# Moving one register read on VectorE and four value passes on TensorE inside an edge loop

### What is the reference?

```python
def _L0_gnn_ref(x, edge_index, edge_weight, Wqkv, bqkv, Wo, bo, W1, b1, g1, beta1, g2, beta2):
    ...
    bias = jnp.full((n, n), NEG, dtype=x.dtype)
    bias = bias.at[diag, diag].set(0.0)
    bias = bias.at[dst, src].set(edge_weight.astype(x.dtype))
    qkv = x @ Wqkv.T + bqkv
    ...
    scores = jnp.einsum('hnd,hmd->hnm', q, k) / np.sqrt(HEAD_DIM)
    scores = scores + bias[None, :, :]
    attn = jax.nn.softmax(scores, axis=-1)
    out = jnp.einsum('hnm,hmd->hnd', attn, v)
    ...
edge_index = jnp.stack([src, dst])
x = _layernorm(x + _L0_gnn_ref(x, edge_index, edge_weight, ...), axis=-1)
x = _layernorm(x + _L1_gnn_ref(x, L1_gnn_wc, L1_gnn_wn, L1_gnn_bias, edge_index), axis=-1)
x = _layernorm(x + _L2_gnn_ref(x, edge_index, ...), axis=-1)
x = _layernorm(x + _L3_gnn_ref(x, edge_index, L3_gnn_W, L3_gnn_b), axis=-1)
```

### What does the change do?

The read of the next chunk's word moves from behind the `clear` of group 3 to the end of group 2, behind its weight one-hot. And the value passes of chunks 13 to 15 run behind the second group of their chunk, where `beside` has nothing left to do, that of chunk 12 behind its last group; before, the last four ran after the whole loop.

```diff
@@ vector
                         win = clear(g + q, q, base)
-                        if q == GI - 1 and c + 1 < NI:
-                            word = word_of(c + 1)
                         if q < GI - 1 or c + 1 < NI:
                             base = window_start(word, (q + 1) % GI)
                         if more:
@@
                         fold(g + q, q, win)
                         if more:
                             chunk_weight(c + 2, q)
+                        if q == GI - 2 and c + 1 < NI:
+                            word = word_of(c + 1)
@@ tensor
                         group(c * GI + q, q, c % 2, src_hot_of(c))
-                        if q == 1 and c + AHEAD < NI:
-                            beside(c + AHEAD)
-                    if c < NI - NB:
+                        if q == 1:
+                            if c + AHEAD < NI:
+                                beside(c + AHEAD)
+                            else:
+                                value_pass(c)
+                    if c + AHEAD < NI:
                         value_pass(c)
-                for c in range(NI - NB, NI):
-                    value_pass(c)
```

### What does the profiler show before the change?

The page is one execution under the profiler, slowest core; times in us unless marked ns, Lnnn a source line. Parts: engine busy times, 40 slices in busy tenths (PEclk is TensorE's granted clock), DMA queues, the critical chain, the costliest instruction groups (busy, mean ns, idle before and its releaser), DMA issues.

```text
span 502.2 us, 7056 instructions
## 1 busy us (share of the span) xinstructions
PE 449.2 (89%) x2313; PEld 265.8 (53%) x2313; DVE 310.1 (62%) x654; ACT 177.5 (35%) x353; POOL 153.2 (31%) x166
## 2 busy tenths in 40 slices
PE   5999988886889999989999998788887999999995
PEld 2532354444569995434444456655643886443442
DVE  7789999888496794794134103779998300356115
ACT  3489467643286723122101123332423231012010
POOL 5099643433500070321006300654516200012000
PEclk9999999998679999989999999989999899999998
DMA  7700000000260045630500200000004000000002
GB/s 258 282 0 1 1 3 1 1 4 2 88 250 0 3 137 199 219 116 0 148 0 0 85 0 0 1 0 1 1 1 168 1 0 0 1 0 0 0 1 84
DMA packets 13602, 25.82 MB, mean 51 GB/s; under 512 B 896, under 2 KB 1280, under 8 KB 13568
## 3 DMA queue, kind: packets, MB, share of 16 engines
q1 hardware_dynamic: 13568, 25.38, 14.5%
HBM read 24.33 MB, written 1.05 MB: 51 GB/s over the span
## 4 chain that ended last, share of the span: by engine, by line
PE 63%; DVE 27%; ACT 4%; issue 4%; DVEq 1%; DMA 0%; SPq 0%; ACTq 0%
PE ring L1240 31%; PE banks L1418 6%; PE ring L1246 4%; DVE G L1191 4%; DVE G L1185 4%; DVE G L1202 3%; PE banks L1530 3%; DVE HH L908 3%; PE ring L1530 3%; PE ring L1342 2%; PE ring L1278 2%; PE ring L1365 2%; PE ring L1514 2%; PE ring L1329 2%; DVE W_SD L938 2%
## 5 line engine op out<-in xcount | busy, mean ns | idle before, releaser
L1240 PE MATMUL ring<-G,WA 128*128 128x512 f32 x160 | 71.9, 605 | 3.1 <-ACT WA L593 2.5
L523 POOL TENSOR_TENSOR RB<-X,vec 128x512 f32<-128x512 f32 x16 | 21.1, 1324 | 151.1 <-DVE X L1082 111.8
L1240 PEld LDWEIGHTS ring<-G,WA 128*128 128x128 f32 x160 | 30.4, 194 | 39.5 <-issue 36.8
L1086 DVE TENSOR_TENSOR HH<-ring,RB 128x512 f32<-128x512 f32 x14 | 9.6, 685 | 54.7 <-PE ring L1240 54.7
L473 POOL TENSOR_TENSOR A_SD<-A_SD,HH 128x96 f32 x64 | 27.4, 428 | 45.8 <-ACT HH L647 37.8
L607 ACT ACTIVATE sd<-mv,eps 128x1 f32<-128x1 f32 x32 | 9.4, 295 | 86.9 <-DVE mv L1062 86.9
L1185 DVE TENSOR_REDUCE G<-ring 128x256 f32<-128x2048 f32 x8 | 18.3, 2292 | 30.2 <-PE ring L1514 30.0
L593 ACT ACTIVATE WA<-ring 128x512 f32<-128x512 f32 x40 | 23.2, 591 | 35.5 <-PE ring L1246 35.5
L557 POOL TENSOR_TENSOR G<-G 128x1024 f32<-128x1024 f32 x7 | 16.5, 2354 | 54.1 <-ACT G L725 35.9
L908 DVE TENSOR_REDUCE HH<-banks 128x6 f32<-128x768 f32 x32 | 28.4, 951 | 1.9 <-PE banks L1322 1.7
L1418 PE MATMUL banks<-VB,WA 128*128 128x64 f32 x256 | 29.5, 274 | 0.0
(11 more groups left out here) (210 smaller groups left out, 959.3 us busy)
## 6 DMA issues: line engine op xcount, KB each, us to landing
WA<-in_wqkv SPq DMA_DIRECT2D x2, 1024.0 KB, 8.5
WB<-in_wo SPq DMA_DIRECT2D x2, 1024.0 KB, 6.7
WC<-in_w SPq DMA_DIRECT2D x2, 1024.0 KB, 7.7
G<-in_w SPq DMA_DIRECT2D x1, 2048.0 KB, 10.9
G<-in_w SPq DMA_DIRECT2D x2, 1024.0 KB, 6.7
WA<-in_xT SPq DMA_DIRECT2D x4, 256.0 KB, 4.8
WA<-in_wqkv SPq DMA_DIRECT2D x4, 256.0 KB, 4.9
vec<-in_g SPq DMA_DIRECT2D x4, 256.0 KB, 8.6
```

The lines of the kernel that those rows point to most:

```text
L523: pool.tensor_tensor(out_, x_, vec[:, slot[vector], :], ALU.add).then_inc(resid_ready, 1)
L1240: last = nc.tensor.matmul(t[:, :], lhs(k), rhs_(k), start=(k == 0), stop=(k == n_k - 1))
```

### What were the times without the change?

| | before |
|---|---|
| median of 3 runs | 502.38 us |
| the profiled execution's own time | 503.89 us |
| its span | 502.2 us |
| busy over the span: PE, DVE, ACT, POOL | 449.2, 310.1, 177.5, 153.2 us |
| edge loop on VectorE, first clear to end of last fold | 63.20 to 133.39 us |
| loop's last part, 126 to 134 us: granted TensorE clock | 0.50 |
| the same from 134 to 136, and from 136 to 140 us | 0.90, 1.00 |
| 142 to 148 us, and from 150 us | 0.50, 1.00 |

### What happened to the run time?

Run time stayed within half a per cent, down by 0.43%.

The changed kernel took 500.23 us (median of 20 runs, 497.80 to 505.85), the kernel before 502.18 us in the same rounds (median of 20, 500.60 to 504.24). The ratio is 0.9957 with a 95% interval of 0.994 to 0.9975: 2.2 us faster (0.0043 x 502.18), with 1.3 to 3.0 us inside the interval. Disturbed runs are left out of the ratio.

The account below looks back on a forecast made before the run. The prediction took VectorE to set the edge loop's pace and TensorE the end after it. 502.4 less 1.5 (passes) less 2.2 (read), and the weight of the better case, gave 498.4 us, range 494.0 to 501.0.

Parts of the forecast that it names:

- Step one: Between edge loop and first row minimum: value passes leave the path, transposes start behind the last fold; 2.17 us saved, net 1.5.
- The deduction: At the transposes of W: about 0.6 us taken back, as dense passes no longer stand ahead to raise the clock.
- Step two: In the edge loop on VectorE: moving the word's read gains 0.1 to 0.2 us a chunk, about 2 us over 14.
- The better case: In the edge loop: the read runs on during the one-hot, all 5.5 us go, time near 495 us; chance 3 in 10.
- The way to a slower end: Last groups of the loop: half-clock value passes delay them, clock stays low into layer 0's softmax, read exposed longer; near 504 us.

### Why was the prediction right in direction and half wrong in its terms?

**The main cause.** The kernel before did four V passes (matmuls that make layer 0's V) on TensorE behind the edge loop, ahead of the transposes of W, and its trace has them at half clock: 5.4 us, so that the first matmul of the transposes started 2.60 us after the last fold. The changed kernel does the passes inside the last chunks, where TensorE would have waited, and transposes 0.08 us after the last fold. From the last fold to the first row minimum it takes 1.99 us instead of 4.04. That the passes are the cause is shown by the times: with the passes moved alone the kernel took 500.64 us (ratio 0.9966, 0.994 to 0.9992), with the read moved alone 502.24 us (ratio 1.001, 0.9986 to 1.0034), and with both 500.23 against 502.18 us (ratio 0.9957); the first two intervals overlap by 0.0006. The 2.05 us at the row minimum is about the size of the 2.2 us measured, but it comes from one pair of traces.

**What made the late passes dear** is the clock under them. With the passes done in the chunks and once more after the loop, the granted clock was 1.00 over 128 to 134 us, the four late passes took 3.5 us, the transposes' first matmul started 0.44 us after the last fold (2.60 us in the kernel before), and the first row minimum came 1.89 us after the loop. With the read moved alone, and the passes still late, the trace had full clock there too, and the row minimum came 1.88 us after the loop. So at full clock most of the late work fits under the last folds. With three of the four passes left out the clock over 120 to 128 us was 0.54, and the row minimum came 1.53 us after the loop. In these traces either is enough: nothing late, or a full clock under what is late. The kernel before had neither in its trace.

**Step one, the passes: "2.17 us saved", less 0.6 us because the dense passes would no longer raise the clock.** The mechanism was right, and both terms were near. The 2.17 us ran from the last fold to an early weight load of the transposes; their first matmul, which is what counts, came 2.60 us after the fold before and 0.08 us after it now, so order gave 2.52 us. The deduction came too: the clock fell while TensorE waited for the last folds, and from the first matmul of the transposes to the row minimum it took 1.91 us instead of 1.44, 0.47 us lost. With the passes moved alone the clock was still 1.00 there in the trace, and the stretch took 1.45 us. Together 2.05 us, where the forecast had 1.5 (2.17 less 0.6 is 1.57). What I hadn't looked at is what comes later: passes in the thin chunks kept the clock at 1.00, where it had been 0.55 over 120 to 128 us, and after the low stretch it was 0.98 over 142 to 152 us instead of 0.70. The lead over the kernel before went from 2.33 us at the first row minimum to 2.80 us at the first scaling of layer 0's output, 0.28 us of each from the loop's earlier end. No run shows that this later gain belongs to the change: with the read alone moved the stretch from the loop's end to that scaling was 1.95 us shorter than before as well (50.65 against 52.60 us), and the median time was no better.

**Step two, the read: 0.1 to 0.2 us a chunk, "about 2 us over 14 chunks".** This is the term that failed. The reason for doubting the move was right: the stretch between fold and clear was already full of the window address, 0.36 us of it, and a read there would hold the stream. The size was wrong: I had given the read some overlap with the one-hot, and it gained none, as the window address already took the time of the one-hot and the read came on top. In the first chunk the clear moved from 0.36 to 0.84 us behind the fold, and the step from clear to fold lost about the same; the chunk took 4.39 us, before 4.40. With the read moved alone the loop took 69.91 us, with the passes moved alone 69.97, against 70.19 before, so 0.2 to 0.3 us came from either edit and the read's own share is within that. With every read doubled the loop was 8.56 us longer, 0.57 us a read.

That the clear does not wait for the one-hot is seen in the trace of the change itself. It starts 0.93 us after the start of the one-hot when that takes 0.45 us (65.82 to 66.75), and 0.94 us when it takes 0.58 us (79.38 to 80.32). What it waits for is the stream: the read (its three instructions take 0.30, 0.19 and 0.02 us there), then the arithmetic of its own window. Of this the Trainium skill says, on the page Advanced Engine Details and Errata, in the section Sequencer Loop, that other engine instructions can be read and queued while a control instruction executes. In the kernel before, the next engine instruction behind the read was a one-hot that uses no value of it, and VectorE still idled 0.41 us ahead of it: for this read on VectorE the measurement decides.

**The better case, all 5.5 us gone (3 in 10),** did not come, for the same reason. **The way to a slower end,** passes at half clock that delay the last groups, did not come either: the passes ran at full clock, 1.09 us each, and the last fold ended 0.28 us earlier than before.

**The sum.** Forecast 3.7 us (the read as 2.2, where its own working had said about 2), 4.0 with the weight of the better case, so 498.4 us. That weight was too small by its own chance: 3 in 10 of the 3.7 us between 498.7 and 495 is 1.1 us, which would have given 497.6. Measured 2.2 us, 500.23 us, inside the range of 494.0 to 501.0 but near its upper end, and the gain of 0.43% falls short of the 0.5% to which I had given 0.77; "within 0.5%" had 0.19. Two errors ran against each other: the passes were worth more in the traces, the read next to nothing. With the passes at 1.5 us and the read at nothing the sum would have been 500.9, only just inside the range.

**What stays open.** Each kernel has one trace, and the times of one kernel differ by several us from run to run. From the end of the loop to the first scaling of layer 0's output the traces took 52.60 us (before), 50.08 (after), 49.20 (passes alone), 50.65 (read alone), 50.13 (passes twice) and 55.10 (three passes left out), with granted clocks of 0.70, 0.98, 1.00, 0.86, 0.98 and 0.50 over 142 to 152 us. So a single pair of traces can differ by 2 us there with the passes left where they were. How often the kernel before meets half clock under its late passes was not counted, and with it stays open how the 2.2 us are made up from run to run. That the one trace with late passes at full clock, that of the read moved alone, was the fastest of its twelve runs, 499.75 against 502.24 us, suggests that late passes mostly meet half clock; it doesn't show it.

### What carries over to other kernels?

Idle time marked "issue" is only worth what the instruction stream can do elsewhere at the same time: before moving a register read, look at the register instructions in the stretch to which it goes, not only at the engine's busy time there. Work that isn't urgent belongs into stretches in which TensorE waits for another engine, and not in front of the next stage: it leaves the path. It can hold the clock while it lasts (1.00 against 0.55 over 120 to 128 us here), but the wait behind it can then take the clock down under the next stage: the transposes of W ran at half clock and lost 0.47 us. And an edit that repeats a value may take away more instructions than the one line that it drops; compare the instruction lists first.

### What did the runs show of the hardware that I had not expected?

- One read of a word into a register on VectorE costs its stream 0.48 us, and the second of two 0.63 us (idle time 0.48 and 1.11 us), with next to nothing overlapped. Before the change the next engine instruction, which does not need the value, came 0.41 us late.
- The granted clock takes another course in two kernels that give TensorE the same work in the same order. With late passes behind thin chunks it was 0.50 over 128 to 134 us in the trace of the kernel before, and 1.00 in that of the kernel with the read alone moved. The Trainium skill, on the page TensorE: Matmul & The Clock Gate, in the section What's actually happening, says that the point of change varies from run to run for the same kernel, by 500 ns either way. These traces agree that it moves, though they are of two kernels, whose loops began 1.44 us apart. The full clock came back over 134 to 135 us (0.79) in the first, about 1 us after its loop, and over 127 to 128 us (0.61) in the second, about 4 us ahead of the end of its loop. That is more than the page's 500 ns, and here the measurement decides.
- A full clock for TensorE in the loop made VectorE's loop only 0.2 us shorter: 69.90 us with the clock at 1.00 over 120 to 128 us (passes done twice), 70.10 us at 0.54 (three passes left out).
